# Handing out two background queues less often inside a recurrent scan

## The chip, the cores and the metric

The kernel runs on all 8 cores of one Trainium2 chip. Each core works on its own 2 of the 16 sequences and nothing is exchanged between cores. The time of a run is the device time of the slowest core, in microseconds (us). In this text PE is the matrix engine (TensorE), DVE is VectorE, ACT is ScalarE, POOL is GpSimd and SP is SyncE.

## What is computed

A transformer layer with adaptive modulation: a gated linear recurrence with a prediction error, then a feed-forward network whose weights are fake-quantized to 8 bits. Cut to what matters here:

```python
def attn(x, decay, Wr, br, Wg, bg, Wo, bo, ln_w, ln_b):
    z = sigmoid(einsum('bld,ed->ble', x, Wg) + bg)
    def step(h, inp):
        x_t, z_t = inp
        error = x_t - (h @ Wr.T + br)
        h_new = sigmoid(decay) * h + (1 - sigmoid(decay)) * (z_t * error)
        return h_new, h_new
    _, y = scan(step, zeros, (x, z))          # 2048 steps, one after another
    return einsum('bld,ed->ble', layernorm(y) * ln_w + ln_b, Wo) + bo

def fake_quant_weight(w):                     # W_fc (4096x1024), W_proj (1024x4096)
    scale = max(abs(w)) / 127
    return clip(round(w / scale), -128, 127) * scale

h = layernorm(x) * (1 + ca) + sa
x = x + ga * attn(h, ...)
h = layernorm(x) * (1 + cb) + sb
x = x + gb * ffn(h, fake_quant_weight(W_fc), fake_quant_weight(W_proj), ...)
```

## The kernel before

There are three stages with a barrier between them. The first (`max_phase` 0, up to about 640 us) loads and transposes the square weights and computes the modulation vectors. The second holds the recurrence, and everything here happens in it. The third does the output projection, the second layer norm and the feed-forward network in tiles of 512 tokens; it reads the quantized weights that the second has written to `wqfc_h` and `wqpr_h` in device memory.

**The scan.** The loop `for t in range(1, L)` at L942 has 2047 steps. A step puts 64 small matmuls on PE (L956 and L963, 128x128 weights from `wrT`, 2 columns, one for each sequence). They wait for the state of the step before (`y_fm`, written by L986 and L996). DVE then does six operations of 8 columns in two halves: L977, L983, L986 on the first half of the outputs, L990, L993, L996 on the second, and last L999, which multiplies the new state by the decay for the next step. After every 128 steps `emit_flush` normalizes, transposes and stores 128 states.

**The order is the order of the program.** Each engine runs its instructions in the order in which they were emitted. Two lists of background work are threaded into the loop. After L999 of step t, `drain_quant` takes items from `qitems` and `drain_p1` takes items from `p1q`, and what an item emits stands in each engine's queue behind step t and ahead of step t+1.

**The projection items.** `p1q` holds 600 items for six tiles of 256 tokens; each tile has 100 items and may start from step t = 257, 513, ..., 1537. It must be complete when the scan reaches it: before step 512 for the first, and the assertion at L951 looks for that. A tile has 4 token groups with 9 items each (`i_load`, `i_st1` reduction on DVE and square on ACT, `i_st2` four small statistics operations, `i_st3` on ACT, `i_st4` two small operations, `i_xn` on ACT, `i_mod` two 1024-column operations on DVE, `i_tr` eight transposes on PE, `i_ev` their copy by DVE) and 16 gate groups with 4 items each (`zi_mm` eight matmuls of 256 columns on PE, L646; `zi_ev` a sigmoid on ACT, L656; `zi_u` two operations on DVE, L664 and L667; `zi_v` two more, L675 and L681).

**The quantization items.** `qitems` holds 1602: one to start, 128 to find the two maxima, one to finish that, and then 23 for each of 64 granules of 128x1024 weights. A granule is `qi_load` (a 512 KB load on the POOL queue, L778), `qi_q` (DVE, L787), `qi_abs` (ACT, L793 and L794), `qi_b0` (L799) and `qi_b0b` (L803), six pairs of `qi_bj` (L807) and `qi_bjs` (L810), `qi_rnd` (L814), `qi_sca` (L817), `qi_sgm` (L821), all on DVE, `qi_tr` (eight transposes on PE, L829), `qi_ev` (copy by DVE, L838) and `qi_out` (a 256 KB store on the POOL queue, L850). Each item waits for the one that it needs. On the POOL queue a load stands behind the store of the granule before, and `dma_fence` makes each transfer wait until the one issued before it has landed. `qload` has two buffers.

What is left in `qitems` after the loop is emitted by L1006, behind the last flush and ahead of the barrier.

Of the kernel before, what the change touches and what calls it, by code (L numbers as in the profile page):

```python
# [109 lines left out]
def build_program(L=2048, max_phase=4):  # L110
# [598 lines left out]
    def drain_p1(t, n):  # L709
        while n > 0 and p1pos[0] < len(p1q) and p1q[p1pos[0]][0] <= t:  # L710
            p1q[p1pos[0]][1](em)
            p1pos[0] += 1
            n -= 1
# [147 lines left out]
    def drain_quant(n):  # L861
        while n > 0 and qpos[0] < len(qitems):
            qitems[qpos[0]](em)
            qpos[0] += 1
            n -= 1
# [76 lines left out]
    for t in range(1, L):  # L942
        B = t // 128
        buf = B % 2
        pbuf = ((t - 1) // 128) % 2
        par = t % 2
        po = t % 128
        ppo = (t - 1) % 128
        if po == 0:
            emit_flush(B - 1)  # L950
            assert p1pos[0] >= p1_need.get(B, 0), (B, p1pos[0])  # L951
        em.wait("te", "s_dv", base_dv + 2 * t)
        prev0 = pbuf * 2048 + ppo * 16
        for e_ in range(KC):
            hb = (e_ // 4) * 512
            fn0 = lambda e, e_=e_, hb=hb, prev0=prev0: e.matmul(  # L956
                ps_sc[:, hb + (e_ % 4) * 2:hb + (e_ % 4) * 2 + 2],
                wrT[:, 0 * D + e_ * 128:0 * D + (e_ + 1) * 128],
                y_fm[:, prev0 + 0:prev0 + 2],
                start=(e_ % 4 == 0), stop=False)  # L960
            em.op("te", fn0)
            for k in range(1, KC):
                fn = lambda e, e_=e_, k=k, hb=hb, prev0=prev0: e.matmul(  # L963
                    ps_sc[:, hb + (e_ % 4) * 2:hb + (e_ % 4) * 2 + 2],
                    wrT[:, k * D + e_ * 128:k * D + (e_ + 1) * 128],
                    y_fm[:, prev0 + k * 2:prev0 + k * 2 + 2],
                    start=False, stop=(k == KC - 1 and e_ % 4 == 3))
                if k == KC - 1 and e_ in (3, KC - 1):
                    m_mm_h[e_ // 4] = em.op("te", fn, inc="s_mm")
                else:  # L970
                    em.op("te", fn)
        if po == 0:
            em.wait("ve", "s_fl", flush_ev.get(B - 2, 0))
        cur0 = buf * 2048 + po * 16
        uv0 = (B % 4) * 2048 + po * 16
        em.wait("ve", "s_mm", m_mm_h[0])
        em.op("ve", lambda e, uv0=uv0: e.tensor_tensor(  # L977
            scan_tmp[:, 0:8], ps_sc[:, 0:8],
            u_st[:, uv0:uv0 + 8], op=ALU.mult))
        if t == 1:  # L980
            em.op("ve", lambda e, prev0=prev0: e.tensor_tensor(
                scan_tmp[:, 32:48], y_fm[:, prev0:prev0 + 16], dec_bc[:], op=ALU.mult))
        em.op("ve", lambda e, uv0=uv0: e.tensor_tensor(  # L983
            scan_tmp[:, 16:24], v_st[:, uv0:uv0 + 8], scan_tmp[:, 0:8],
            op=ALU.subtract))
        em.op("ve", lambda e, cur0=cur0: e.tensor_tensor(  # L986
            y_fm[:, cur0:cur0 + 8], scan_tmp[:, 32:40], scan_tmp[:, 16:24],
            op=ALU.add), inc="s_dv", drain=False)
        em.wait("ve", "s_mm", m_mm_h[1])
        em.op("ve", lambda e, uv0=uv0: e.tensor_tensor(  # L990
            scan_tmp[:, 8:16], ps_sc[:, 512:520],
            u_st[:, uv0 + 8:uv0 + 16], op=ALU.mult))
        em.op("ve", lambda e, uv0=uv0: e.tensor_tensor(  # L993
            scan_tmp[:, 24:32], v_st[:, uv0 + 8:uv0 + 16], scan_tmp[:, 8:16],
            op=ALU.subtract))
        em.op("ve", lambda e, cur0=cur0: e.tensor_tensor(  # L996
            y_fm[:, cur0 + 8:cur0 + 16], scan_tmp[:, 40:48], scan_tmp[:, 24:32],
            op=ALU.add), inc="s_dv")
        em.op("ve", lambda e, cur0=cur0: e.tensor_tensor(  # L999
            scan_tmp[:, 32:48], y_fm[:, cur0:cur0 + 16], dec_bc[:], op=ALU.mult),  # L1000
            drain=False)
        if t >= 2:
            drain_quant(1)
        drain_p1(t, 2)
    emit_flush(NCH - 1)
    drain_quant(10 ** 9)  # L1006
    m_wq_all = em.cnt["s_gd"]
# [287 lines left out]
```

How the kernel before makes its waits and increments, by code:

```python
    @staticmethod  # L78
    def _replay(eng, entries):
        for entry in entries:
            if entry[0] == "op":
                instr = entry[1](eng)
                for sem, k in entry[2]:
                    instr.then_inc(sem, k)
            elif entry[0] == "wait":
                eng.wait_ge(entry[1], entry[2])
            else:
                eng.drain()
# [14 lines left out]
        def _w(eng):  # L103
            for name in ("s_ld", "s_gd", "s_scd", "s_uv", "s_ydma", "s_out"):
                if em.cnt[name] > 0:
                    eng.wait_ge(em.sems[name], em.cnt[name])
```

## Time and profile before

| | us |
|---|---|
| median of 2 runs | 8908.46 (8905.92 to 8910.99) |
| the profiled execution | 8904.07 |
| span of its slowest core (core 0) | 8902.5 |
| spans of the 8 cores | 8881.6 to 8902.5 |
| PE busy on core 0 | 5760.2 (65%) |
| DVE busy | 4470.4 (50%) |
| ACT busy | 853.0 (10%) |
| mean granted PE clock | 0.602 of full speed |

The slowest core is the one whose trace is read. "Busy" sums the instructions of an engine; an engine that is busy for half of the span can still hold up the end if the work is a chain that passes through it. A timeline lists instructions by start time, merged where they repeat; what stands in brackets is the idle time of the engine ahead of the instruction and who ended it. Clock 0.50 in a row is 1.2 GHz on PE and 1.00 is 2.4 GHz.

### The profile page before, as it was taken

The numbers are of one execution on the slowest core, as the hardware profiler recorded it, in microseconds if no ns is written. First come the engines' busy times: TensorE is split into PE (matmuls) and PEld (weight loads), VectorE is DVE, ScalarE is ACT, GpSimd is POOL, SyncE is SP. The second block draws the span as 40 slices with busy tenths as digits, with TensorE's granted clock in tenths as the row PEclk, the third lists the DMA queues.
The fourth block names the chain that finished last, engine by engine and source line by source line (L and its number), as shares of the span: only waits on it lengthen the run. The fifth ranks groups of instructions, "written<-read, shape, count | busy, mean of one in ns | idle before, by whom it ended". The sixth has DMA issues, their size and how long they took to land. (4 is left out here: it accounts for less than half of the span.)

```text
span 8902.5 us, 324148 instructions; the slowest of 8 cores (8881.6 to 8902.5 us)
## 1 busy us (share of the span) xinstructions
PE 5760.2 (65%) x140178; PEld 4561.9 (51%) x140178; DVE 4470.4 (50%) x17546; ACT 853.0 (10%) x1129; POOL 254.2 (3%) x438
## 2 busy tenths in 40 slices
PE   2644666666666666666666666666666677777777
PEld 2013666566666656666665666566666533333333
DVE  1436666766676676667666766744444311111111
ACT  0001000100100010000001000100000022222222
POOL 0010000000000000000000000000000000000000
PEclk9865555555555555555555555555555588888988
DMA  2111210000000000000000000000000023232322
GB/s 71 71 50 37 93 38 16 21 20 14 25 14 16 15 24 14 20 26 11 18 14 25 14 16 18 20 7 3 6 3 5 17 87 107 99 102 90 105 98 95
DMA packets 114058, 344.46 MB, mean 39 GB/s; under 512 B 42301, under 2 KB 51133, under 8 KB 103386
## 3 DMA queue, kind: packets, MB, share of 16 engines
q0 software_dynamic: 53632, 243.62, 8.2%
q1 hardware_dynamic: 50682, 71.69, 2.5%
q8 instruction: 1109, 18.17, 0.8%
q10 hardware_dynamic: 8320, 8.39, 0.3%
q14 instruction: 315, 2.58, 0.1%
HBM read 281.73 MB, written 41.94 MB: 36 GB/s over the span
## 5 line engine op out<-in xcount | busy, mean ns | idle before, releaser
L956 PE MATMUL ps_sc<-y_fm,wrT 128*128 128x2 bf16 x16376 | 2700.0, 165 | 1944.0 <-DVE y_fm L996 1932.6
L963 PE MATMUL ps_sc<-y_fm,wrT 128*128 128x2 bf16 x114632 | 3727.6, 165 | 1.8 <-issue 1.8
L963 PEld LDWEIGHTS ps_sc<-y_fm,wrT 128*128 128x128 bf16 x114632 | 3600.9, 104 | 2.0 <-issue 0.9
L956 PEld LDWEIGHTS ps_sc<-y_fm,wrT 128*128 128x128 bf16 x16376 | 1704.5, 104 | 2102.9 <-issue 2102.0
L977 DVE TENSOR_TENSOR scan_tmp<-ps_sc,u_st 128x8 f32<-128x8 f32 x2047 | 341.5, 167 | 1043.7 <-PE ps_sc L963 925.2
L990 DVE TENSOR_TENSOR scan_tmp<-ps_sc,u_st 128x8 f32<-128x8 f32 x2047 | 341.4, 167 | 255.2 <-PE ps_sc L963 248.6
L810 DVE TENSOR_TENSOR qr<-qr,qt 128x1024 f32<-128x1024 f32 x384 | 468.1, 1219 | 0.0
L999 DVE TENSOR_TENSOR scan_tmp<-y_fm,dec_bc 128x16 f32<-128x16 bf16 x2047 | 357.5, 175 | 198.0 <-issue 12.8
L986 DVE TENSOR_TENSOR y_fm<-scan_tmp 128x8 bf16<-128x8 f32 x2047 | 343.3, 168 | 163.4 <-issue 13.4
L983 DVE TENSOR_TENSOR scan_tmp<-v_st,scan_tmp 128x8 f32<-128x8 bf16 x2047 | 343.1, 168 | 163.7 <-issue 15.1
L996 DVE TENSOR_TENSOR y_fm<-scan_tmp 128x8 bf16<-128x8 f32 x2047 | 343.1, 168 | 160.8 <-issue 10.4
L993 DVE TENSOR_TENSOR scan_tmp<-v_st,scan_tmp 128x8 f32<-128x8 bf16 x2047 | 341.9, 167 | 162.3 <-issue 13.4
L1211 DVE TENSOR_SCALAR s<-ps_lo 16x512 bf16<-16x512 f32 x8 | 5.4, 678 | 682.9 <-PE ps_lo L1205 682.9
L793 ACT ACTIVATE qa<-qr,vecs 128x1024 f32<-128x1024 f32 x64 | 73.4, 1147 | 2813.3 <-DVE qr L787 2813.3
L1185 PE MATMUL ps_mm<-actT,wqf_sb 128*128 128x512 bf16 x1024 | 246.0, 383 | 62.3 <-ACT h L1196 50.3
L1252 DVE COPY att_tm<-ps_bf 128x1024 bf16<-128x1024 bf16 x32 | 22.1, 692 | 501.7 <-PE ps_bf L1247 497.8
L807 DVE TENSOR_SCALAR qt<-qr 128x1024 f32<-128x1024 f32 x384 | 263.6, 686 | 0.9 <-issue 0.9
L355 PE MATMUL ps_sc<-wmodf,siluT 128*1 128x512 f32 x384 | 198.9, 645 | 91.2 <-DMA wmodf<-wmod 84.9
L1185 PE MATMUL ps_sc<-actT,wqf_sb 128*128 128x512 bf16 x1024 | 243.0, 380 | 3.6 <-DMA wqf_sb<-wqfc_h 3.6
L646 PE MATMUL ps_mm<-actT,wgT 128*128 128x256 bf16 x1024 | 223.5, 396 | 23.8 <-ACT tm_a L656 17.4
L1226 PE MATMUL ps_mm<-h,wqp_sb 128*128 128x512 bf16 x1024 | 226.3, 379 | 17.4 <-ACT att_fm L1236 8.2
L890 ACT COPY y_tm<-ps_bf 128x1024 bf16<-128x1024 bf16 x32 | 32.4, 1012 | 2095.7 <-PE ps_bf L884 2095.7
(202 smaller groups left out, 4375.5 us busy)
## 6 DMA issues: line engine op xcount, KB each, us to landing
wqf_sb<-wqfc_h POOLq DMA_DIRECT2D x128, 512.0 KB, 4.0
wqp_sb<-wqpr_h POOLq DMA_DIRECT2D x64, 1024.0 KB, 5.4
x_sb<-x SPq DMA_DIRECT2D x64, 512.0 KB
qload<-W_fc POOLq DMA_DIRECT2D x64, 512.0 KB, 3.7
qload<-W_proj POOLq DMA_DIRECT2D x64, 512.0 KB, 3.9
wmodf<-wmod POOLq DMA_DIRECT2D x8, 3072.0 KB, 11.2
out<-x_sb SPq DMA_DIRECT2D x32, 512.0 KB, 2.6
ynT_h<-ystage SPq DMA_DIRECT2D x32, 256.0 KB, 2.6
```

Source lines behind the costliest of these rows:

```text
L807: em.op("ve", lambda e, j=j: e.tensor_scalar(qt[:], qr[:], j - 0.5, float(j), op0=ALU.is_ge, op1=ALU.mult))
L810: em.op("ve", lambda e: e.tensor_tensor(qr[:], qr[:], qt[:], op=ALU.subtract))
L956: fn0 = lambda e, e_=e_, hb=hb, prev0=prev0: e.matmul(ps_sc[:, hb + (e_ % 4) * 2:hb + (e_ % 4) * 2 + 2], wrT[:, 0 * D + e_ * 128:0 * D + ( ...
L963: fn = lambda e, e_=e_, k=k, hb=hb, prev0=prev0: e.matmul(ps_sc[:, hb + (e_ % 4) * 2:hb + (e_ % 4) * 2 + 2], wrT[:, k * D + e_ * 128:k * D ...
L977: em.op("ve", lambda e, uv0=uv0: e.tensor_tensor(scan_tmp[:, 0:8], ps_sc[:, 0:8], u_st[:, uv0:uv0 + 8], op=ALU.mult))
L983: em.op("ve", lambda e, uv0=uv0: e.tensor_tensor(scan_tmp[:, 16:24], v_st[:, uv0:uv0 + 8], scan_tmp[:, 0:8], op=ALU.subtract))
L986: em.op("ve", lambda e, cur0=cur0: e.tensor_tensor(y_fm[:, cur0:cur0 + 8], scan_tmp[:, 32:40], scan_tmp[:, 16:24], op=ALU.add), inc="s_dv" ...
L990: em.op("ve", lambda e, uv0=uv0: e.tensor_tensor(scan_tmp[:, 8:16], ps_sc[:, 512:520], u_st[:, uv0 + 8:uv0 + 16], op=ALU.mult))
L993: em.op("ve", lambda e, uv0=uv0: e.tensor_tensor(scan_tmp[:, 24:32], v_st[:, uv0 + 8:uv0 + 16], scan_tmp[:, 8:16], op=ALU.subtract))
L996: em.op("ve", lambda e, cur0=cur0: e.tensor_tensor(y_fm[:, cur0 + 8:cur0 + 16], scan_tmp[:, 40:48], scan_tmp[:, 24:32], op=ALU.add), inc=" ...
L999: em.op("ve", lambda e, cur0=cur0: e.tensor_tensor(scan_tmp[:, 32:48], y_fm[:, cur0:cur0 + 16], dec_bc[:], op=ALU.mult), drain=False)
L1185: em.op("te", lambda e, k=k, pb=pb, base_w=base_w: e.matmul(pb[0][:, pb[1]:pb[1] + NT3], wqf_sb[:, base_w + k * 128:base_w + (k + 1) * 128 ...
```

## The change

The change touches only how often the two lists are served. `drain_quant(1)` was called in every step from t = 2; now it is called only in steps whose number is not a multiple of 3. `drain_p1(t, 2)` was called in every step; now `drain_p1(t, 1)` is called in even steps. No item is altered, and their order within each list stays.

```diff
-        if t >= 2:
+        if t >= 2 and t % 3 != 0:
             drain_quant(1)
-        drain_p1(t, 2)
+        if t % 2 == 0:
+            drain_p1(t, 1)
     emit_flush(NCH - 1)
     drain_quant(10 ** 9)
```

## Rows read from the trace of the kernel before

**Rows 1.** The loop on the slowest core (columns: stretch, length, busy us (count) of PE, PEld, DVE, ACT, POOL; clock; DMA).
```profile
804.00:7086.00 6282.00, 4080.48 (x132915) 3875.58 (x132913) 3898.14 (x16545) 395.30 (x495) 101.84 (x190) 0.50 0.06 20
```

**Rows 2.** Stretches read through L999 (one a step): 50-step projection stretches, first and sum of six; quantization-only; neither.
```profile
1572.30:1763.55 191.25, 8.73 (x50) 0.50 0.06 19
...
sum 1148.32, DVE 52.43; mean DVE 8.74
...
2012.24:2347.53 335.29, 20.97 (x120) 0.50 0.05 15
...
6010.24:6342.51 332.27, 20.94 (x120) 0.50 0.01 3
```

**Rows 3.** Waits from 804 to 7085 us (columns: total us, times, longest us).
```profile
PE ps_sc L956 <- DVE y_fm L996: 1932.6, 1956, 4.8
...
DVE scan_tmp L977 <- PE ps_sc L963: 924.0, 1278, 2.2
```

**Rows 4.** Timeline of VectorE, quantization-only steps (columns: start us, us, engine, line, operation, tiles).
```profile
4722.03 0.69 DVE L807 TENSOR_SCALAR qt<-qr 128x1024 f32<-128x1024 f32 x1
4723.09 0.17 DVE L977 TENSOR_TENSOR scan_tmp<-ps_sc,u_st 128x8 f32<-128x8 f32 x1 [0.38 <-PE ps_sc L963]
...
4724.43 0.17 DVE L996 TENSOR_TENSOR y_fm<-scan_tmp 128x8 bf16<-128x8 f32 x1
...
4724.78 1.22 DVE L810 TENSOR_TENSOR qr<-qr,qt 128x1024 f32<-128x1024 f32 x1
...
4727.21 0.17 DVE L996 TENSOR_TENSOR y_fm<-scan_tmp 128x8 bf16<-128x8 f32 x1
```

**Rows 5.** Timeline of TensorE, then VectorE, a gate matmul group after a short step.
```profile
2501.69 1.87 PE L646 MATMUL ps_mm<-actT,wgT 128*128 128x256 bf16 x8
...
2502.42 0.17 DVE L996 TENSOR_TENSOR y_fm<-scan_tmp 128x8 bf16<-128x8 f32 x1
...
2505.83 0.17 DVE L996 TENSOR_TENSOR y_fm<-scan_tmp 128x8 bf16<-128x8 f32 x1
```

**Rows 6.** Timeline of VectorE, the four instructions of u and v in one step.
```profile
2410.82 0.50 DVE L664 TENSOR_SCALAR u_st<-tm_a,vecs 128x128 bf16<-128x128 f32 x1
...
2411.67 0.78 DVE L675 SCALAR_TENSOR_TENSOR v_st<-actT,vecs,u_st 128x128 bf16<-128x128 bf16 x1
...
2413.15 0.17 DVE L977 TENSOR_TENSOR scan_tmp<-ps_sc,u_st 128x8 f32<-128x8 f32 x1 [0.16 <-issue]
```

**Rows 7.** Timeline of VectorE, a reduction and small statistics operations.
```profile
3291.05 1.22 DVE L572 TENSOR_REDUCE stat<-x_sb 128x1 f32<-128x1024 f32 x1
3292.34 0.15 DVE L579 TENSOR_SCALAR stat<-stat 128x1 f32<-128x1 f32 x1
...
3293.43 0.17 DVE L977 TENSOR_TENSOR scan_tmp<-ps_sc,u_st 128x8 f32<-128x8 f32 x1 [0.16 <-issue]
```

**Rows 8.** Timelines of VectorE and POOL from one granule's end to the next; waits for the load.
```profile
4498.43 0.69 DVE L838 COPY qstage<-ps_x 128x1024 bf16<-128x1024 bf16 x1
...
4499.73 0.55 POOL L850 DMA_DIRECT2D wqpr_h<-qstage  x1 [60.02 <-DVE qstage L838]
4503.09 0.53 POOL L778 DMA_DIRECT2D qload<-W_proj  x1 [2.80 <-DMA wqpr_h<-qstage]
...
4507.17 0.76 DVE L787 TENSOR_SCALAR qr<-qload,vecs 128x1024 f32<-128x1024 f32 x1 [0.41 <-DMA qload<-W_proj]
...
  DVE qr L787: 17.3, 30
```

**Rows 9.** Timeline of ACT, magnitude and sign of one granule.
```profile
5744.85 1.15 ACT L793 ACTIVATE qa<-qr,vecs 128x1024 f32<-128x1024 f32 x1 [3.31 <-DVE qr L787]
5745.90 1.13 ACT L794 ACTIVATE qsgn<-qr,vecs 128x1024 bf16<-128x1024 f32 x1
```

**Rows 10.** Timeline of TensorE and VectorE in the last flush: eight transposes, then their copy.
```profile
7092.43 1.01 PE L922 MATMUL ps_bf<-id_b,y_tm 128*128 128x128 bf16 x8 [5.71 <-ACT y_tm L917]
...
7093.61 0.69 DVE L928 COPY ystage<-ps_bf 128x1024 bf16<-128x1024 bf16 x1 [2.67 <-PE ps_bf L922]
```

## The prediction

> **What bounds the kernel now.** I read the stages first, since a share of the whole span mixes them. The loop takes 6282 of some 8900 us at a PE clock of 0.50 [rows 1]. In it neither PE (4080 us busy) nor DVE (3898 us) is full: PE waits for the new state from DVE for 1933 us and DVE waits at L977 for PE for 924 us [rows 3]. So the scan is a ring through both engines, and what counts is the length of a step. The windows give it: 332.27 us / 120 = 2.77 us where no list is served, 335.29 / 120 = 2.79 us where only quantization is, and 1148.3 us / 300 = 3.83 us in the six stretches that also carry two projection items a step [rows 2]. One quantization item a step costs 0.02 us; two projection items cost over 1 us.
>
> The reason is the room that DVE has while PE multiplies. A 0.69 us item leaves DVE idle for another 0.38 us; a 1.22 us item leaves none, and its step is 4727.21 - 4724.43 = 2.78 us, 0.03 to 0.04 longer than its shortest neighbours [rows 4]. Consecutive operations start their duration plus 0.07 us apart (1.29 for 1.22 [rows 7]). I take it that a step has room for 1.25 us of DVE time so counted, and that each further microsecond lengthens the step by one. The check is the step with u and v together: 2413.15 - 2410.82 = 2.33 us up to L977, less the last 0.07 [rows 6], is 1.01 us over the room, and two projection items really cost about that [rows 2].
>
> **What the change does, by counting.** Of steps 2 to 2047, 682 are multiples of 3, so the loop serves 1364 of the 1602 quantization items. 238 are left: eight of granule 53 and ten whole granules. The last flush comes first in every queue, and then they run with no scan beside them. Before, the list was empty at step 1603, with the last 444 steps carrying nothing. The projection list still finishes: 100 items take 200 steps from t = 258 and end at 456, before 512, and so for each tile.
>
> **The cost: the tail.** One granule alone is a chain. L787 takes 0.75 us [rows 8]; ACT needs 1.05 + 1.13 for magnitude and sign [rows 9], with 0.1 for each of the two waits 2.4 us. Then DVE has nine operations of the 1.22 kind, 1.29 apart (L803, six L810, L814, L821), seven of the 0.69 kind, 0.76 apart (L799, six L807), and L817, which I count like L787 at 0.82: 9 x 1.29 + 7 x 0.76 + 0.82, less the last gap, is 17.7 us. The eight transposes need 7093.61 - 7092.43 = 1.18 us up to the copy, with the wait ahead 1.3 [rows 10], and the copy 0.69. Then comes the part that the loop hid: the store starts 0.6 us after the copy's end, the next load is issued only when the store has landed, and the next L787 starts at 4507.17, 8.05 us after the copy ended at 4499.12, having waited for the load [rows 8]. Nothing can lie under this, since the load stands behind the store in POOL's queue and L787 of the next granule is DVE's next instruction. Sum: 0.75 + 2.4 + 17.7 + 1.3 + 0.7 + 8.0 = 30.9 us a granule. Ten are 309 us. The partial granule is 0.76 + 1.29 + 1.29 + 0.82 + 1.22 + 1.3 + 0.69 = 7.4. The tail is 316 us. Its bounds: 29.5 a granule if the reload takes 7 us, 32.5 if the waits between engines are half a microsecond longer in all and a sigmoid, root or refetch gap comes in; 302 to 332 us.
>
> The Trainium skill, "DMA: Bandwidth & Descriptors", "Rules for kernel authors", says to issue a transfer early and wait on its semaphore late, so that its fixed cost overlaps with compute. By that rule, with two buffers, the 8 us would vanish. The rows speak against it here, because the code issues the load late [rows 8]; it is the second rival below.
>
> **The gain: the loop.** Before, the projection stretches cost 1148.3 - 300 x 2.77 = 317 us over plain steps [rows 2]. After, 600 steps carry one item each. Even steps that are multiples of 6 (one in three) have no quantization item beside it, the other two have one. Of 23 quantization items 9 count 1.29 us, 10 count 0.77 and 4 (load, magnitude, transposes, store) leave DVE free. What exceeds the room of 1.25:
>
> v counts 2413.15 - 2411.67 - 0.07 = 1.41 [rows 6]: 0.16 alone, 0.93 beside a 0.77, 1.45 beside a 1.29. Mean beside a quantization item (9 x 1.45 + 10 x 0.93 + 4 x 0.16) / 23 = 1.00; over all (0.16 + 2 x 1.00) / 3 = 0.72; times 96 is 69 us.
> u counts 0.85: 0, 0.37, 0.89; mean 0.51, over all 0.34, times 96 is 33 us.
> For the 24 token groups, in the same way: the reduction (1.29) 0.60, the four small operations (3293.43 - 3292.34 - 0.07 = 1.02 [rows 7]) 0.43, the modulation (2 x 0.76, estimated from the 0.69 us kind) 0.83, the two small ones (0.5) 0.15, the copy (0.77) 0.30; in all 2.3 x 24 = 55 us.
> The gate matmuls are where the change takes a cover away. Before, L646 was emitted one step behind u and v; DVE was then late by a microsecond, and PE did its 1.87 us while the ring stood anyway. Now DVE is on time. The trace has the case: behind a short step, L646 starts at 2501.69 and the step runs from 2502.42 to 2505.83, 3.41 us [rows 5], 0.65 more than plain. 96 x 0.65 = 62 us; the DVE item of that step is then free. Eight transposes (1.01 us on PE [rows 10]) are counted at nothing: they lie in the time in which PE waits for DVE, and if they did not fit, 24 groups at 0.3 us would be 7 us.
>
> Sum 219 us, so 317 - 219 = 98 us gained. Two small terms: granules come 1.5 times as slowly, so most of the 17.3 us that L787 waited for its load [rows 8] go (10, since some waits overlap projection steps already counted), and 238 fewer items at 0.02 to 0.03 us [rows 2] give 6. The loop gets 114 us shorter. Bounds: 80, if the gate matmuls cost a full 1.0 us each or the room is 1.15; 145, if half of them are covered.
>
> Phase 3 sees no change: the barrier follows the last copy, PE is at 0.50 ahead of it now [rows 1] and has less to do there after, and the last store lands some 3 us after it, long before its weights are asked for.
>
> **Sum.** 8904.1 + 316 - 114 = 9106 us for an execution like the profiled one. The median shown is 4 us above that execution, so 9110 us, 2.3% over 8908.5. The measurement of this kernel can tell about 2%, here 178 us; that lies just under the net 202.
>
> **Rivals.**
> *Spread items all hide* (not slower). If one projection item a step fitted under PE together with its partner, the loop would win the whole 317 + 16 us and the tail's 316 would be paid: 8891 us. For it: beside a 0.69 us item DVE still idles 0.38 us [rows 4]. Against: u with a 1.22 us item is already 0.89 over, and L646 is a PE cost. It decides from a gain of 138 us upward, which puts the time under the 2% mark: the 219 would have to be below 195. Partly true is not rare: if the quantization items met mostly cheap partners, or half of the gate matmuls were covered, 30 us go. Chance of such a partial or full case 0.17; the typical time 9075.
> *The tail overlaps.* If loads ran under the granule before, a granule would be 22.9 us, the tail 236, the time 9030. The code's order forbids it. Chance 0.05.
> *No gain in the loop.* If the scan's step is lengthened by single items as much as by pairs (PE stalls for other waits, gate matmuls cost over 1.5 us each), the time is 8908 + 316 = 9224. Rows 5 bound it; chance 0.06.
> *Main case*, slower by 170 to 250 us: 0.72, with its own range 9078 to 9158.
>
> **How the numbers follow.** The range reaches from the partial hiding (9065) to a dearer tail with a smaller gain (316 + 16 - 80: 9160, and 10 for gaps between engines that the loop never showed): 9065 to 9170, leaving out the overlapping tail, the fully hidden items and the ungained loop. Slower by over 2% (above 9087) has most of the main case, 0.65, and all of the ungained loop, 0.06: 0.71. Faster by over 2% would need the tail to be free as well: 0.01. The rest, 0.28, is within 2%.
>
> **What would show it.** The loop should end near 6970 instead of 7085 us. Behind the last flush some 316 us should follow in which DVE is busy for two thirds, PE hardly, with ten L778, each behind an L850, and about 31 us from one L787 to the next. The projection stretches should last 200 steps at about 3.1 us. The idle time ahead of L977 for PE should grow. The time at L1006 being under 270 us, or the step with L646 near 2.8 us, would prove me wrong.

## The result

The changed kernel takes 9132.1 us (median of 11 runs, 9123.7 to 9142.2) against 8909.5 us of the kernel before on the same chips: a ratio of 1.0238, with a 95% interval of 1.0218 to 1.0258. It is slower by 2.4%, or 223 us; the prediction was 9110 us, slower by 2.3%. The profiled execution has a span of 9127.7 us on its slowest core, which is core 0 as before. In some executions of these kernels the cores of one die show a lower clock and take longer; the times of the experiments below are medians of the other executions.

The slices of the page show where the time is (forty equal slices; busy tenths, and the PE clock in tenths):

```profile
PE   2644666666666666666666666666664067777777
...
DVE  1435555666666566666656656665555511111111
...
PEclk9865555555555555555555555555555578898988
```

The 31st slice has PE at 0 and DVE at 5, which the kernel before did not have. The stages, with the columns of [rows 1], put numbers to it:

```profile
805.80:6990.00 6184.20, 4054.52 (x132818) 3876.90 (x132818) 3721.85 (x16344) 373.20 (x475) 90.48 (x169) 0.50 0.06 19
6990.00:7007.00 17.00, 3.92 (x32) 3.24 (x32) 7.47 (x19) 7.57 (x10) 0.00 (x0) 0.50 0.06 15
7007.00:7322.00 315.00, 10.25 (x82) 7.91 (x83) 185.38 (x195) 21.86 (x20) 10.80 (x20) 0.50 0.08 26
7322.00:7340.00 18.00, 6.13 (x14) 2.60 (x13) 0.69 (x1) 2.55 (x3) 1.99 (x3) 0.50 0.34 112
```

From the first L996 to the last, the loop takes 6183.8 us instead of 6280.2, which is 96.4 less. The last flush then takes another 16.8 us, as before. Then comes the new stretch, from 7006.5 to the last L838's end at 7323.7: 317.2 us, in which PE works for 10 us and DVE for 185. The part behind it is 3 us longer. That is the whole balance: 317.2 - 96.4 + 4.4 for the ends is 225.2, the difference of the two spans.

One granule of the tail, in a timeline of VectorE and POOL (start, duration, idle ahead in brackets; lines left out in between belong to the same granule):

```profile
7044.21 0.69 DVE L838 COPY qstage<-ps_x 128x1024 bf16<-128x1024 bf16 x1 [1.44 <-PE ps_x L829]
7045.52 0.55 POOL L850 DMA_DIRECT2D wqpr_h<-qstage  x1 [27.20 <-DVE qstage L838]
7048.73 0.53 POOL L778 DMA_DIRECT2D qload<-W_proj  x1 [2.66 <-DMA wqpr_h<-qstage]
7052.72 0.75 DVE L787 TENSOR_SCALAR qr<-qload,vecs 128x1024 f32<-128x1024 f32 x1 [7.82 <-DMA qload<-W_proj]
...
7055.86 0.69 DVE L799 TENSOR_SCALAR qt<-qa 128x1024 f32<-128x1024 f32 x1 [2.39 <-ACT qsgn L794]
...
7075.14 0.69 DVE L838 COPY qstage<-ps_x 128x1024 bf16<-128x1024 bf16 x1 [1.44 <-PE ps_x L829]
```

From copy to copy it is 30.93 us. The store starts 0.6 us behind the copy, and the load only when the store has landed. DVE stands for 7.82 us, then 2.39 for ACT and 1.44 for PE. The waits of the tail sum to (us, times, longest):

```profile
DVE qr L787 <- DMA qload<-W_proj: 77.8, 10, 7.9
...
DVE qt L799 <- ACT qsgn L794: 23.8, 10, 2.4
DVE qstage L838 <- PE ps_x L829: 15.9, 11, 1.5
```

In the loop, the windows of the same 200 steps of each tile (steps 257 to 456 and so on), read through L999, first of the kernel before and then of the changed one:

```profile
sum 3764.70, DVE 209.57; mean DVE 34.93
```

```profile
1572.05:2183.45 611.40, 34.96 (x200) 0.50 0.05 14
...
sum 3660.62, DVE 209.75; mean DVE 34.96
```

These 1200 steps, six flushes among them, get 104 us shorter. The other 846 lose 8 of that again. By the starts of L996 the 310 of them from step 1605 on, which carried nothing before and now carry quantization, are 5 us longer, those between the tiles 4 us longer, and those ahead of the first tile 1 us shorter.

### The profile page after: what moved, and what is told of

It is laid out like the page before. It is cut to its first block and busy times, and to the rows that moved or that the text cites. A ratio compares the mean times of both kernels' runs of the same rounds, so it can differ in the third digit from the quotient of the medians.

```text
span 9127.7 us, 324148 instructions; the slowest of 8 cores (9108.4 to 9127.7 us)
## 1 busy us (share of the span) xinstructions
PE 5747.1 (63%) x140178; PEld 4571.7 (50%) x140178; DVE 4482.4 (49%) x17546; ACT 852.6 (9%) x1129; POOL 254.2 (3%) x438
## 5 line engine op out<-in xcount | busy, mean ns | idle before, releaser
L977 DVE TENSOR_TENSOR scan_tmp<-ps_sc,u_st 128x8 f32<-128x8 f32 x2047 | 341.1, 167 | 1137.7 <-PE ps_sc L963 1033.6
L999 DVE TENSOR_TENSOR scan_tmp<-y_fm,dec_bc 128x16 f32<-128x16 bf16 x2047 | 357.8, 175 | 200.3 <-issue 16.1
L996 DVE TENSOR_TENSOR y_fm<-scan_tmp 128x8 bf16<-128x8 f32 x2047 | 343.1, 168 | 163.2 <-issue 13.8
L986 DVE TENSOR_TENSOR y_fm<-scan_tmp 128x8 bf16<-128x8 f32 x2047 | 343.1, 168 | 161.5 <-issue 11.7
L983 DVE TENSOR_TENSOR scan_tmp<-v_st,scan_tmp 128x8 f32<-128x8 bf16 x2047 | 342.6, 167 | 160.8 <-issue 11.3
L993 DVE TENSOR_TENSOR scan_tmp<-v_st,scan_tmp 128x8 f32<-128x8 bf16 x2047 | 342.2, 167 | 160.3 <-issue 10.5
L829 PE MATMUL ps_x<-id_b,qb 128*128 128x128 bf16 x512 | 64.9, 308 | 306.1 <-DVE qb L821 306.1
L646 PE MATMUL ps_mm<-actT,wgT 128*128 128x256 bf16 x1024 | 223.6, 396 | 21.7 <-ACT tm_a L656 17.5
```

What stands on the lines that cost most here:

```text
L977: em.op("ve", lambda e, uv0=uv0: e.tensor_tensor(scan_tmp[:, 0:8], ps_sc[:, 0:8], u_st[:, uv0:uv0 + 8], op=ALU.mult))
L983: em.op("ve", lambda e, uv0=uv0: e.tensor_tensor(scan_tmp[:, 16:24], v_st[:, uv0:uv0 + 8], scan_tmp[:, 0:8], op=ALU.subtract))
L986: em.op("ve", lambda e, cur0=cur0: e.tensor_tensor(y_fm[:, cur0:cur0 + 8], scan_tmp[:, 32:40], scan_tmp[:, 16:24], op=ALU.add), inc="s_dv" ...
L993: em.op("ve", lambda e, uv0=uv0: e.tensor_tensor(scan_tmp[:, 24:32], v_st[:, uv0 + 8:uv0 + 16], scan_tmp[:, 8:16], op=ALU.subtract))
L996: em.op("ve", lambda e, cur0=cur0: e.tensor_tensor(y_fm[:, cur0 + 8:cur0 + 16], scan_tmp[:, 40:48], scan_tmp[:, 24:32], op=ALU.add), inc=" ...
L999: em.op("ve", lambda e, cur0=cur0: e.tensor_tensor(scan_tmp[:, 32:48], y_fm[:, cur0:cur0 + 16], dec_bc[:], op=ALU.mult), drain=False)
```

## Experiments

All were run against the kernel before on the same chip. "Loop" is the time between the first and the last L996 of the slowest core of the profiled execution. The stretch behind the loop, the flush and the tail is not in it; that stretch differed by up to 20 us between the profiled executions. On the eight cores of one execution the loop agrees within 8 us (6182.4 to 6186.3 in the changed kernel, 6274.5 to 6281.0 before).

**Each half of the change alone.**

```diff
-        if t >= 2:
+        if t >= 2 and t % 3 != 0:
             drain_quant(1)
         drain_p1(t, 2)
```

> Only the first half of the change: quantization items in two of three steps, projection items two a step as before. Priced theory (a step has room for 1.25 us of DVE time, what exceeds it is paid; what is left over is paid in a serial tail): the loop loses about 50 us, because 100 of the 300 steps that carry two projection items lose their third item, and the tail costs the 317 us that the trace of the changed kernel shows: 8909 + 317 - 50 = 9176 us. Rival 1, the whole gain of the loop comes from thinner quantization: 9132 us, as the full change. Rival 2, it comes wholly from spreading the projection: 9226 us.

Measured: 9175.5 us, ratio 1.0298 (1.0280 to 1.0315). The loop is 6218.8 us, 61 less than before, and the tail is there with the same length, 316.8 us. By the starts of L996 the 300 steps with two projection items give 52 of the 61, which is the price expected, and the other steps give 10. That the time still met the 9176 expected is partly luck: the stretch behind the tail was 20 us longer than before in the profiled execution. Its stages:

```profile
804.90:7024.00 6219.10, 4070.64 (x132818) 3867.27 (x132818) 3727.30 (x16343) 373.32 (x475) 90.46 (x169) 0.50 0.06 18
...
7041.00:7357.00 316.00, 11.12 (x88) 8.51 (x88) 185.76 (x196) 21.86 (x20) 10.80 (x20) 0.50 0.08 26
```

```diff
         if t >= 2:
             drain_quant(1)
-        drain_p1(t, 2)
+        if t % 2 == 0:
+            drain_p1(t, 1)
```

> Only the second half of the change: one projection item in even steps, one quantization item in every step as before; nothing is left for a tail. Priced theory: spreading saves about 40 us net, because u and v no longer stand in one step, while each now has a quantization item beside it and the 96 gate matmul groups lose their cover (0.66 us each, 63 us): 8909 - 40 = 8869 us. Rival 1 (gain is from quantization alone): 8909 us. Rival 2 (gain is from spreading alone): 8813 us.

Measured: 8880.6 us, ratio 0.9969 (0.9957 to 0.9981), faster by less than half a percent. The loop is 6244.2 us, 36 less than before. The stretch behind it was 15 us longer in this execution, so that its own time shows only 21 of them (8883.1 against 8904.1), and the medians show 29.

The rivals of both runs fall. The gains of the loop, 61 and 36, add up to 97, against 96.4 for the whole change, and the tail belongs to the first half alone. The second half would have been a small gain by itself.

**Is the tail a chain through the late load?** The changed kernel, with each load issued right behind the first operation of the granule before it (shortened: `load`, `quant` and `rest` stand for lists that hold each granule's `qi_load`, its `qi_q` and its other items):

```diff
-        qitems += ([qi_load, qi_q, qi_abs, qi_b0, qi_b0b] + bit_items +
-                   [qi_rnd, qi_sca, qi_sgm, qi_tr, qi_ev, qi_out])
+    qitems.append(load[0])
+    for g in range(64):
+        qitems.append(quant[g])
+        if g + 1 < 64:
+            qitems.append(load[g + 1])
+        qitems += rest[g]          # qi_abs ... qi_out, in the same order
```

> The changed kernel with the load of a granule issued right behind the first operation of the granule before it, instead of behind that granule's store. Same instructions, same rates. Serial tail theory: the 7.8 us that DVE waits ahead of each of ten L787 in the tail go, and the granule falls from 31 to 23 us: 9132 - 79 = 9053 us. Rival, the wait in the tail is for something that an earlier issue does not move (the transfer itself, or the engines' hand-overs): 9125 to 9132 us.

Measured: 9065.3 us, ratio 1.0180 (1.0155 to 1.0204), 67 below the changed kernel. The tail is 242.9 us instead of 317.2, and its pitch 23.4 us a granule on average instead of 31.0; the loop is 4 us longer (6187.7). VectorE and POOL in its tail (the lines have moved by one):

```profile
7020.89 0.69 DVE L839 COPY qstage<-ps_x 128x1024 bf16<-128x1024 bf16 x1 [1.44 <-PE ps_x L830]
7021.81 0.75 DVE L788 TENSOR_SCALAR qr<-qload,vecs 128x1024 f32<-128x1024 f32 x1 [0.23 <-issue]
7022.19 0.55 POOL L851 DMA_DIRECT2D wqpr_h<-qstage  x1 [84.83 <-DVE qstage L839]
...
7024.95 0.69 DVE L800 TENSOR_SCALAR qt<-qa 128x1024 f32<-128x1024 f32 x1 [2.38 <-ACT qsgn L795]
7025.36 0.53 POOL L779 DMA_DIRECT2D qload<-W_proj  x1 [2.62 <-DMA wqpr_h<-qstage]
...
7044.23 0.69 DVE L839 COPY qstage<-ps_x 128x1024 bf16<-128x1024 bf16 x1 [1.44 <-PE ps_x L830]
```

DVE's wait ahead of its first operation fell from 7.82 to 0.23 us; those for ACT and PE stayed. The load still stands behind the store on POOL's queue, but it now fetches the granule after the one that DVE has just begun, and it has all of that one's time to land. The rule of the Trainium skill that the prediction set aside ("DMA: Bandwidth & Descriptors", "Rules for kernel authors": issue early, wait late) is right as soon as the code follows it, and is worth 74 us of tail. Of the 77.8 us of waits, 2.3 stay as the ten gaps of 0.23 us, and 1.3 go to one more operation ahead of the first copy: a load has moved from what is left over into the loop, so one DVE item more is left.

**What is the uncovered gate group?** The changed kernel, with the eight matmuls of L646 in two items of four (shortened; `...` stands for the operands):

```diff
-                for k in range(KC):
+                for k in range(4):                  # item zi_mm
                     em.op("te", lambda e, c=c, k=k, pz=pz: e.matmul(...))
+            def zi_mm2(em, c=c, pz=pz):
+                for k in range(4, KC):
+                    em.op("te", lambda e, c=c, k=k, pz=pz: e.matmul(...))
                 p1m[('zmm', pz)] = em.inc_last("te", "s_mm")
-            return [zi_mm, zi_ev, zi_u, zi_v]
+            return [zi_mm, zi_mm2, zi_ev, zi_u, zi_v]
```

> The changed kernel with each gate group of eight matmuls of 256 columns cut into two items of four, in two even steps. Same matmuls, 96 more items; a tile then takes 232 steps instead of 200. Theory that the uncovered gate group overruns the time in which PE waits for DVE: four matmuls take about 0.85 us and fit, so the 0.66 us of each of 96 steps goes, less what a quantization item beside it now costs: 9132 - 60 = 9072 us. Rival, the 0.66 us is the latency of starting another matmul group between two steps: the number of groups doubles, and the time rises to about 9190 us. Rival, it is already hidden: 9132 us.

Measured: 9083.2 us, ratio 1.0195 (1.0177 to 1.0212), 49 below the changed kernel. The loop is 6136.8 us, 47 less, with the tail at 317.4. A step with one half, from TensorE and VectorE (here L654 is the second half and L1004 is what L996 was):

```profile
2604.10 1.01 PE L654 MATMUL ps_mm<-actT,wgT 128*128 128x256 bf16 x4
...
2604.87 0.17 DVE L1004 TENSOR_TENSOR y_fm<-scan_tmp 128x8 bf16<-128x8 f32 x1
...
2607.65 0.17 DVE L1004 TENSOR_TENSOR y_fm<-scan_tmp 128x8 bf16<-128x8 f32 x1
```

2.78 us, against 3.41 with the whole group in [rows 5]: half a group fits. The rival in which each start of a group costs is refuted, since twice as many groups are faster. The gain of 47 is less than the 60 expected, but not at the gate groups. By the starts of L996 and L1004, with 2.767 us for a plain step, the 96 steps with a whole group stood 64 us over plain ones, and the 192 with half a group stand 4 us over: the 60 are there. What is lost again lies in the steps without a projection item, 51 us over plain instead of 37 (49 to 55 against 35 to 38 over the eight cores). It is not in the price list, and its cause stays open.

**The same items, placed so that nothing is left over.** Four more kernels start from the changed one. In the first, quantization catches up from step 1334 on. In the second, it skips only the steps whose projection item has DVE work. In the third, the gate groups are cut as well, and in the fourth the loads are issued early too.

The diff has one line for each of the first two (shortened):

```diff
-        if t >= 2 and t % 3 != 0:
+        if t >= 2 and (t % 3 != 0 or t >= 1334):                  # catch up
+        if t >= 2 and not (t % 2 == 0 and next_item_is_heavy(t)):  # apart
             drain_quant(1)
         if t % 2 == 0:
             drain_p1(t, 1)
```

Here `next_item_is_heavy` looks whether the next projection item is one of `i_st1`, `i_st2`, `i_st4`, `i_mod`, `i_ev`, `zi_u` and `zi_v`.

> The changed kernel, but from step 1334 on a quantization item is served in every step, so that the 238 items that the changed kernel leaves behind fit into the loop and nothing is left for a tail. Priced theory: the tail's 317 us go and the loop gets some 20 us longer than in the changed kernel: 9132 - 317 + 20 = 8835 us, below the kernel before. Rival, quantization items cost in the loop what they cost alone (1.3 us each without the waits): 9132 - 317 + 240 = 9055 us.

Measured: 8827.6 us, ratio 0.9920 (0.9890 to 0.9949). The loop is 6208.3 us, 24.5 longer than in the changed kernel for 238 more items, and the tail is gone. The kernel is 0.8% faster than the one before. An item in the loop costs 0.10 us on average where 30.9 / 23 = 1.34 us is its price in the tail.

> Projection items one in even steps, as in the changed kernel; a quantization item in every step except those whose projection item has DVE work (reduction, statistics, modulation, copy, u, v). Nothing is left for a tail. Priced theory: no step then holds two DVE items, and what is left over plain steps is 96 gate groups at 0.66, v at 0.16 and the modulation at 0.3, about 90 us with the gaps, instead of 318: 8909 - 225 = 8684 us. Rival, pairs are not what the steps pay for: the time of the catch-up kernel, about 8835 us.

Measured: 8681.2 us, ratio 0.9746 (0.9721 to 0.9772). The loop is 6046.7 us, 233 less than before.

> As the kernel with the items apart, and the gate groups cut in two. Priced theory: another 60 us less, since the loop then has nearly only plain steps: 8625 us. Rivals: 8684 us (the gate groups are hidden when the rest is thin) or more (each start of a group costs).

Measured: 8615.1 us, ratio 0.9675 (0.9653 to 0.9696). The loop is 5991.0 us, 289 less. It is 3.2% below the kernel before and 5.7% below the changed one, with the same number of instructions (324148).

> As the last one, with the loads issued early as well. There is no tail here, so the serial theory leaves only the waits of L787 in the loop, 17 us in all in the kernel before: 8610 to 8625 us. Rival, early loads disturb the loop through the memory or the POOL queue: above 8640 us.

Measured: 8621.4 us, ratio 0.9705 (0.9656 to 0.9753; one of its four executions took 8690.5), no different from the one before it; its loop is 5993.1 us. Without a tail the early load has little to save: with the late one, DVE waits for the loads for 6 us in all.

The same 1200 steps read through the last DVE operation of a step, in the kernel with the items apart and then in the one with the groups cut too:

```profile
sum 3521.16, DVE 209.70; mean DVE 34.95
```

```profile
1563.57:2140.86 577.29, 34.92 (x200) 0.50 0.05 17
...
sum 3458.63, DVE 209.49; mean DVE 34.92
```

These steps fall from 3764.7 us through 3660.6 and 3521.2 to 3458.6 us. The 15 steps with a flush take 283.6 us, which is 18.9 each, or 16 more than a plain step. With six flushes of 16 us taken off, the last sum is 2.80 us a step, close to the 2.77 of a step that carries nothing [rows 2], though all the background work is still in it.

## Why the prediction was right, step by step

**The count** of what is left over was right: the tail has ten L787 and eleven L850, ten whole granules and one partial.

**The tail** was put at 316 us and is 317.2. The granule was put at 30.9 us; the one shown took 30.93 and the ten together 30.98 on average. Its terms fit one by one: from the end of the copy to the next L787 7052.72 - 7044.90 = 7.82 us for the 8.0 put down, the wait for ACT 2.39 for 2.4, the transposes with their wait 1.44 for 1.3. Every term came from rows of the loop, where the wait was hidden, or of the last flush; that the instructions of the tail take the same time without the cover held here on DVE, ACT, PE and POOL. The rival of the overlapping tail (9030 us) fell as argued: it needs the load to be issued early, and the experiment that does so gave its 23 us a granule.

**The loop** was put at 114 us less and is 96.4 less. This is the term that was mis-sized, and within it the price of the single projection items: 219 us over plain steps, where the steps of the changed kernel give 244 (from the starts of L996: 600 steps, 1904.1 us, less 600 x 2.767). By the medians of their steps, over the median plain step of 2.749 us, part of the kinds are as priced: v alone 0.16, beside a 0.77 item 0.94, beside a 1.29 item 1.43 (put down: 0.16, 0.93, 1.45); the gate group 0.66 (0.65). u is 0.45 and 0.95 instead of 0.37 and 0.89. Its first operation starts 0.84 us behind the start of a 0.69 us item, where the sum counts 0.76:

```profile
2809.43 0.69 DVE L807 TENSOR_SCALAR qt<-qr 128x1024 f32<-128x1024 f32 x1
2810.27 0.50 DVE L664 TENSOR_SCALAR u_st<-tm_a,vecs 128x128 bf16<-128x128 f32 x1
```

The code has a wait on a semaphore ahead of L664, and none ahead of v. The other items that begin with such a wait (reduction, modulation, the two small operations, the copy) are 0.05 to 0.12 us dearer than priced beside a quantization item as well; the four small operations, whose first has none, are as priced. That the wait itself costs this, though it has been met, fits all of them, but no run takes the wait away. By medians the sum is 231, 12 more than 219. The other 13 lie between medians and means: gaps on DVE that no one releases, as in this step of the changed kernel with a 1.22 us item and v:

```profile
2815.38 1.22 DVE L810 TENSOR_TENSOR qr<-qr,qt 128x1024 f32<-128x1024 f32 x1
2816.67 0.78 DVE L675 SCALAR_TENSOR_TENSOR v_st<-actT,vecs,u_st 128x128 bf16<-128x128 bf16 x1
...
2818.14 0.17 DVE L977 TENSOR_TENSOR scan_tmp<-ps_sc,u_st 128x8 f32<-128x8 f32 x1 [0.16 <-issue]
...
2819.56 0.17 DVE L996 TENSOR_TENSOR y_fm<-scan_tmp 128x8 bf16<-128x8 f32 x1 [0.42 <-issue]
```

A plain step can let some of these fall into its idle time, and a step that DVE fills pays each in full. The step lengths bear this out: means exceed medians by 0.04 us in the steps with a projection item against 0.02 in those without, and among the former, the gate groups aside, by 0.07 where DVE has more than the room and by 0.02 where it has not. No run tests it by itself. Against the 25 us too much, the steps without a projection item gained 22 instead of the 16 put down.

**The lost cover** of the gate matmuls was the step that the diff shows least, and it is real: the 96 steps cost 64 us over plain ones (put down: 62), and halving the group took 60 of them.

**What would show it** holds in the main. The pitch is 31 us. The loop ends at 6989.7 (put down near 6970, by the gain that was too large), and in the tail DVE is busy for 185 of 315 us, 59% where two thirds were put down. The idle time ahead of L977 for PE grows, from 924 to 1034 us ([rows 3] and this row of the changed kernel's loop):

```profile
DVE scan_tmp L977 <- PE ps_sc L963: 1033.6, 1357, 2.5
```

One line is an error of arithmetic: "200 steps at about 3.1 us" should have read about 2.95, since only every second step carries an item; (3660.6 - 6 x 16) / 1200 is 2.97. The sum did not use it.

**The rivals.** "Spread items all hide" would have been 8891 us; the gain was 96 us where 138 would have taken the result under the mark. "No gain in the loop" would have been 9224. The net of the two errors, 18 us less gain and 1 us more tail, with some 4 us at the ends, is the distance between 9110 and 9132.

## What to carry to other kernels

Background work in the shadow of a dependent chain has two prices: what exceeds the room of a step, and what is left when the chain is over. Work out the room once (here 1.25 us of VectorE in a step of 2.75), and then put no more work on one engine into a step than the room holds, and leave none for the end: an item cost 0.1 us inside and 1.3 outside. Thinning the rate evenly does neither. Whoever spaces items out should also look for what the old pairing covered on the other engine, and for waits that the loop hides, such as a load queued behind a store.

## What was not expected

Cutting a group of matmuls in two, which adds no matmul, was worth more in the loop (47 us) than serving the whole projection queue one item at a time (36 us): 4 matmuls of 256 columns at a granted clock of 0.50 take 1.01 us by the trace and vanish, 8 take 1.87 and cost 0.66. The small gaps of about 0.4 us on VectorE that the profile puts down to no other engine add up as well. In the loop of the changed kernel (waits of VectorE: us, times, longest) two of the seven operations of a step show:

```profile
DVE scan_tmp L999 <- issue: 16.1, 38, 0.5
DVE y_fm L996 <- issue: 13.8, 33, 0.4
```

That is one in some fifty to sixty steps for each of them. L983, L986 and L993 have such gaps too, and the five together stand for 63 us. The kernel before has about as many, so they do not explain the difference between the two. What causes them stays open.
